# A fused gated cross-attention and mixture-of-experts block: down products of the first expert layer from rounded halves

**Trace summary.** The page is one execution under the profiler, slowest core; times in us unless marked ns, Lnnn a source line. Parts: engine busy times, 40 slices in busy tenths (PEclk is TensorE's granted clock), DMA queues, the critical chain, the costliest instruction groups (busy, mean ns, idle before and its releaser), DMA issues. The chain is left out here.

```text
span 1383.0 us, 23486 instructions
## 1 busy us (share of the span) xinstructions
PE 1207.1 (87%) x6698; PEld 1035.8 (75%) x6699; DVE 948.7 (69%) x1653; ACT 755.7 (55%) x1440; POOL 444.1 (32%) x393
## 2 busy tenths in 40 slices
PE   6988499999951599989998999999975799999996
PEld 4566388888841478867886788778765699999995
DVE  5668576666629478837883788588856567776773
ACT  2115366666623267736773677367721566666663
POOL 0001222222310045514551456155600244444442
PEclk9995599999985699999998999999975899999998
DMA  8402677676612622422242224223138432222221
GB/s 304 188 1 88 260 250 243 221 243 230 209 58 95 198 62 67 117 64 62 65 120 64 62 62 123 62 61 85 39 110 333 164 87 34 34 38 38 35 35 26
DMA packets 52306, 160.19 MB, mean 116 GB/s; under 512 B 6816, under 2 KB 24992, under 8 KB 43648
## 3 DMA queue, kind: packets, MB, share of 16 engines
q1 hardware_dynamic: 42000, 142.65, 32.7%
q0 software_dynamic: 9792, 16.52, 5.8%
q10 hardware_dynamic: 432, 0.01, 0.0%
HBM read 102.66 MB, written 21.89 MB: 90 GB/s over the span
## 5 line engine op out<-in xcount | busy, mean ns | idle before, releaser
L1448 POOL TENSOR_TENSOR p_Pr<-p_Pr,p_rden 128x1024 f32<-128x1024 f32 x128 | 242.3, 1894 | 344.2 <-DVE p_rden L1384 344.2
L768 PE MATMUL ps<-e_Ws,e_xT 128*128 128x342 f32 (+1 forms) x1488 | 309.3, 357 | 2.5 <-DVE e_xT L900 2.5
L768 PEld LDWEIGHTS ps<-e_Ws,e_xT 128*128 128x128 f32 x1488 | 250.5, 192 | 23.2 <-issue 3.2
L1335 ACT CAST p_Ph<-ps 128x512 fp32r<-128x512 f32 x256 | 138.7, 591 | 89.9 <-PE ps L1264 89.8
L1392 DVE TENSOR_TENSOR p_Pl<-ps,p_Ph 128x512 fp32r<-128x512 f32 x256 | 164.0, 682 | 14.3 <-ACT p_Ph L1335 14.0
L1379 DVE TENSOR_REDUCE p_nmax<-ps 128x1 f32<-128x1024 f32 x128 | 154.8, 1209 | 13.0 <-PE ps L1255 12.8
L906 DVE TENSOR_TENSOR e_act<-e_act,ps 128x342 f32<-128x342 f32 (+1 forms) x124 | 71.5, 576 | 116.7 <-PE ps L768 111.4
L1327 ACT ACTIVATE p_Pr<-ps,p_nmax 128x1024 f32<-128x1024 f32 x128 | 144.5, 1129 | 11.7 <-DVE p_nmax L1379 11.7
L1255 PE MATMUL ps<-p_K,p_Q 128*128 128x512 f32 x512 | 144.6, 404 | 1.7 <-DMA p_Q<-p_qHL 1.7
L1264 PEld LDWEIGHTS ps<-const,p_Pr 128*128 128x128 f32 x1024 | 116.3, 140 | 39.1 <-DVE p_Pl L1392 18.3
L1264 PE MATMUL ps<-const,p_Pr 128*128 128x128 f32 x1024 | 136.5, 275 | 10.3 <-POOL p_Pr L1448 7.8
(11 more groups left out here) (186 smaller groups left out, 1838.9 us busy)
## 6 DMA issues: line engine op xcount, KB each, us to landing
e_W<-in_We SPq DMA_DIRECT2D x46, 1024.0 KB, 5.6
W_all<-in_We SPq DMA_DIRECT2D x8, 2136.0 KB, 14.5
p_K<-p_kHL SPq DMA_DIRECT2D x64, 256.0 KB, 4.4
p_Q<-p_qHL SPq DMA_DIRECT2D x64, 256.0 KB, 4.5
W_down<-in_We SPq DMA_DIRECT2D x1, 8192.0 KB, 24.0
kv_in<-kv_t SPq DMA_DIRECT2D x3, 2048.0 KB, 10.2
normed<-t_XN SPq DMA_DIRECT2D x8, 512.0 KB, 6.5
X<-in_x SPq DMA_DIRECT2D x1, 2048.0 KB, 12.3
```

The source lines that it names most:

```text
L768: mm = pe.matmul(out, lhs(i, k), rhs(j, k), start=start and m == 0, stop=stop and m == len(parts) - 1)
L1335: act.copy(Ph[(t // 2) % 2][:, 4 * g:4 * g + 4, (t % 2) * P:(t % 2 + 1) * P], ps[:, BTA + g, :].rearrange("p (c q) -> p c q", q=P)).then_i ...
L1448: pool.tensor_tensor(Pr[t % 3][:], Pr[t % 3][:], rden[:, t:t + 1].broadcast_to([P, KEYS]), ALU.mult).then_inc(s_norm, 1)
```

**Timings so far.**

| what | before |
|---|---|
| median time of 3 runs | 1376.99 us (1373.49 to 1379.2) |
| the profiled execution's own time | 1384.9 us |
| its span | 1383.0 us |
| busy, whole span: PE, DVE, ACT, POOL | 1207.1, 948.7, 755.7, 444.1 us |
| first expert layer, 175 to 400 us, busy: PE, DVE, ACT, POOL | 224.22, 149.10, 140.02, 55.57 us |
| granted clock of TensorE in that stretch | 1.00 |
| ScalarE cast of 128x1024 (high half) | 1.05 us |
| VectorE on 128x512 from PSUM (gating) | 0.69 us |
| VectorE weighted output, 128x256 | 0.48 us |
| ScalarE idle before the high half of x, once in a slot | 1.38 us |
| float32r passes of 256 columns in the attention, start to start | 0.12 us |
| GpSimd scatter and gather of a slot, 335.36 to 339.62 us of the span | 4.26 us |

**Reference program.**

```python
x = x + jnp.tanh(g_ffn[0]) * _L0_ffn_ref(_layernorm(x, axis=-1), router_w, router_b, w1, w2)
...
    B, S, DIM, FFN, E = (4, 512, 256, 1024, 8)
    route = jax.nn.softmax(x @ router_w + router_b, axis=1)
    max_ind = jnp.argmax(route, axis=1)
    for e in range(E):
        h = x @ w1[e]
        a, g = jnp.split(h, 2, axis=1)
        y = jax.nn.silu(a) * g @ w2[e]          # w2: 8 x 1024 x 256, float32
        out = jnp.where((max_ind == e)[:, None], y, out)
    out = out * max_prob
```

**Change tried.** For the first expert layer the down product is made from float32r halves too. ScalarE rounds the unit's 128 x 1024 part of `W_down` into `Wd[..., 0, :]` (`high_down`), GpSimd subtracts that from the weights into `Wd[..., 1, :]` (`low_down`), ScalarE writes the turned activation as a high half, and VectorE makes its low half (`low_a`). For each of the four chunks TensorE runs one pass of 512 columns, the high activation against both halves of the weights, and one of 256 columns, the low activation against the high half. The two column halves of the result are added with the gate by two VectorE instructions (`weighted_y`) where there was one.

```diff
--- before.py
+++ after.py
@@ -687,7 +687,13 @@
 
             Ws = [sb(f"Ws{i}", [P, 2, DN.start], F32R) for i in range(2)]
             xT = [sb(f"xT{i}", [P, 2, KC, P], F32R) for i in range(2)]
-            aT = [sb(f"aT{i}", [P, len(cks), P]) for i in range(2)]
+            if resident:
+                aT = [sb(f"aT{i}", [P, len(cks), P]) for i in range(2)]
+            else:
+                aT = [sb(f"aT{i}", [P, 2, len(cks), P], F32R) for i in range(2)]
+                Wd = [sb(f"Wd{i}", [P, len(cks), 2, D], F32R) for i in range(2)]
+                y_part = sb("y_part", [P, D])
+                d_high, d_low, a_low, y_half = (self.sem(pre + n) for n in ("d_high", "d_low", "a_low", "y_half"))
             NX, NY = 2, 1 if resident else 2
             xin = [sb(f"xin{i}", [P, D]) for i in range(NX)]
             act_ = [sb(f"act{i}", [P, half_w]) for i in range(2)]
@@ -729,11 +735,12 @@
 
             def down(ex, j, c, cw):
 
-                if resident:
-                    rows = W[0:cw, bass.ds(ex * 2 + j % 2, 1), DN.start + c * D:DN.start + (c + 1) * D]
-                else:
-                    rows = self.W_down[0:cw, bass.ds(ex * 2 + j % 2, 1), c * D:(c + 1) * D]
+                rows = W[0:cw, bass.ds(ex * 2 + j % 2, 1), DN.start + c * D:DN.start + (c + 1) * D]
                 return rows.rearrange("p a d -> p (a d)")
+
+            def raw_down(ex, j):
+
+                return self.W_down[:, bass.ds(ex * 2 + j % 2, 1), :].rearrange("p a (c d) -> p (a c) d", d=D)
 
             def expert_of(eng, s, needed=True):
 
@@ -789,7 +796,22 @@
                             pe.wait_ge(x_low, s + 1)
                         up(j, 0, A).then_inc(A_done, 1)
 
+                    def wide_D(n, j, s):
+                        pe.wait_ge(a_low, n + 1)
+                        pe.wait_ge(d_low, n + 1)
+                        if j % 2 == 0 and not first(s, 1):
+                            pe.wait_ge(y_read, s)
+                        last = j % 2 == 1
+                        for c in range(len(cks)):
+                            pe.matmul(ps[:, BY, :], aT[j % 2][:, 0, c, :], Wd[j % 2][:, c, :, :].rearrange("p h d -> p (h d)"),
+                                      start=j % 2 == 0 and c == 0, stop=False)
+                            mm = pe.matmul(ps[:, BY, 0:D], aT[j % 2][:, 1, c, :], Wd[j % 2][:, c, 0, :],
+                                           start=False, stop=last and c == len(cks) - 1)
+                        mm.then_inc(D_done, 1)
+
                     def product_D(n, j, s):
+                        if not resident:
+                            return wide_D(n, j, s)
                         ex = expert_of(pe, s)
                         pe.wait_ge(a_ready, n + 1)
                         if j % 2 == 0 and not first(s, 1):
@@ -840,8 +862,20 @@
 
                         act.activation(act_[j % 2][:], ps[:, 2 * (j % 2), 0:half_w], ACT.Silu).then_inc(sil_ready, 1)
 
+                    def high_down(n, j, ex):
+
+                        if not first(n, 2):
+                            act.wait_ge(D_done, n - 1)
+                        act.sem_inc(self.carried, 1)
+                        act.copy(Wd[j % 2][:, :, 0, :], raw_down(ex, j)).then_inc(d_high, 1)
+
                     def copy_a(n, j):
                         act.wait_ge(a_turned, n + 1)
+                        if not resident:
+                            if not first(n, 2):
+                                act.wait_ge(D_done, n - 1)
+                            act.copy(aT[j % 2][:, 0], ps[:, BT + j % 2, :].rearrange("p (c t) -> p c t", t=P)).then_inc(a_ready, 1)
+                            return
                         if not first(n, 2):
                             act.wait_ge(D_done, n - 1)
                         full = len([1 for _, cw in cks if cw == P])
@@ -860,8 +894,11 @@
                     def unit(n, j, s):
 
                         ex_next = expert_of(act, s + 1, resident and exists(n + 2))
+                        ex_now = expert_of(act, s, not resident)
                         if not first(n, 1):
                             copy_a(n - 1, (j + 3) % 4)
+                        if not resident:
+                            high_down(n, j, ex_now)
                         if exists(n + 2):
                             nxt = (j + 2) % 4
                             if resident:
@@ -900,6 +937,11 @@
                         e.tensor_tensor(xT[par][:, 1], ps[:, BX, 0:D].rearrange("p (k t) -> p k t", k=KC),
                                         xT[par][:, 0].bitcast(F32), ALU.subtract).then_inc(x_low, 1)
 
+                    def low_a(n, j):
+                        e.wait_ge(a_ready, n + 1)
+                        e.tensor_tensor(aT[j % 2][:, 1], ps[:, BT + j % 2, :].rearrange("p (c t) -> p c t", t=P),
+                                        aT[j % 2][:, 0].bitcast(F32), ALU.subtract).then_inc(a_low, 1)
+
                     def gate(n, j):
                         e.wait_ge(G_done, n + 1)
                         e.wait_ge(sil_ready, n + 1)
@@ -910,11 +952,20 @@
                         e.wait_ge(D_done, s * 2 + 2)
                         if not first(s, NY):
                             e.wait_ge(y_out[par % NY], y_before(s, par))
-                        e.tensor_scalar(y[par % NY][:], ps[:, BY, 0:D], self.slot_gate[:, bass.ds(s, 1)], None,
-                                        ALU.mult).then_inc(y_read, 1)
+                        gate_of = self.slot_gate[:, bass.ds(s, 1)]
+                        if resident:
+                            e.tensor_scalar(y[par % NY][:], ps[:, BY, 0:D], gate_of, None, ALU.mult).then_inc(y_read, 1)
+                        else:
+                            e.tensor_scalar(y_part[:], ps[:, BY, D:], gate_of, None, ALU.mult).then_inc(y_half, 1)
+                            e.wait_ge(y_half, s + 1)
+                            e.sem_inc(self.carried, 1)
+                            e.scalar_tensor_tensor(y[par % NY][:], ps[:, BY, 0:D], gate_of, y_part[:],
+                                                   ALU.mult, ALU.add).then_inc(y_read, 1)
 
                     def unit(n, j, s):
                         ex = expert_of(e, s + 1, resident and exists(n + 2))
+                        if not resident and not first(n, 1):
+                            low_a(n - 1, (j + 3) % 4)
                         gate(n, j)
                         if exists(n + 2):
                             e.wait_ge(A_high, n + 3)
@@ -935,6 +986,8 @@
                         if n == 0:
                             low_x(0, 0)
                     every(e, unit)
+                    if not resident:
+                        low_a(units - 1, (units - 1) % 4)
                     weighted_y(slots - 1, (slots - 1) % 2)
 
                 @block.gpsimd
@@ -966,11 +1019,20 @@
                                 compute_op=ALU.add)
                         move.then_inc(y_out[u], 16)
 
+                    def low_down(n, j, ex):
+                        pool.wait_ge(d_high, n + 1)
+                        pool.sem_inc(self.carried, 1)
+                        pool.tensor_tensor(Wd[j % 2][:, :, 1, :], raw_down(ex, j), Wd[j % 2][:, :, 0, :].bitcast(F32),
+                                           ALU.subtract).then_inc(d_low, 1)
+
                     def unit(n, j, s):
+                        ex = expert_of(pool, s, not resident)
                         if j % 2 == 0 and exists(n + 2):
                             gather(s + 2, j // 2)
                         if j % 2 == 1 and not first(s, 1):
                             scatter(s - 1, (j // 2 + 1) % 2)
+                        if not resident:
+                            low_down(n, j, ex)
 
                     gather(0, 0)
                     gather(1, 1)
```

**After the run.** Run time went up by 2.5%.

The changed kernel takes 1410.88 us (median of 4 runs, 1408.66 to 1419.59) against 1378.1 us for the kernel before (median of 4 runs, 1373.49 to 1380.92): ratio 1.0253, with a 95% interval of 1.02 to 1.0306. It is 33 us slower.

A forecast was written before the change was run, and what follows sets the result against it. VectorE, held by GpSimd's subtractions, was to set the slot: 8.5 + 3.4 = 11.9 us, about 11 if it wins half. The likeliest 11.1 us, 1.0 us longer over 23 slots, gave 1400 us, range 1362 to 1422.

The forecast's parts named there:

- TensorE would gain 0.30 us a unit: First expert layer, down product: four pass pairs cost 1.42 us instead of 1.72 us, 14 us over 46 units.
- that side: VectorE not held by GpSimd, or only in idle time: kernel at 1364 us; faster by over 0.5% had chance 0.19.
- ScalarE and VectorE could carry their added work: First expert layer: ScalarE's 1.05 us cast fits its idle 1.38 us; VectorE reaches some 8.5 us a slot, below 9.46.
- GpSimd and VectorE would hold each other: First expert layer: a gather copy of 0.77 us showed GpSimd held; if both directions, subtractions hold VectorE up to 1.89 us.
- each GpSimd subtraction can hold VectorE's low halves: Both subtractions meet low halves of weights, costing VectorE 1.9 and some 1.5 us: a slot of 11.9 us.
- its terms (4.26 and twice 1.89 us, together 8.0 us): GpSimd in a first-layer slot: two new subtractions of 1.89 us each on top of 4.26 us.
- The forecast of 11.1 us a slot: First expert layer: the likeliest slot, 1.0 us longer than before, 23 us over 23 slots.
- If VectorE wins half of these meetings: Milder case of VectorE's low halves meeting GpSimd's subtractions: a slot of about 11 us instead of 11.9 us.

**Why the prediction was partly right and partly wrong.**

The main cause: the change puts two subtractions of 128x1024 a slot on GpSimd, and makes GpSimd's queue, stretched by VectorE's low halves, the longest in the first expert layer. A slot lasts 11.42 us, where TensorE set it to 10.06 us before. From the first to the last transpose of x the layer takes 247.5 us in place of 218.3 us, which is 29 of the 33 us lost. In the queue, from start to start, are two subtractions (2.34 and 2.33 us), two one-element index copies with the gap behind them (2.01 and 2.02 us) and two issues of indirect DMAs (1.53 and 1.19 us). A copy takes 1.2 us where 0.2 us is its free value: it is held by VectorE's low halves of the up weights (subtractions of 128x1024, the rounded weights from the weights). With those low halves cut to 4 of 1024 columns, the same six steps took 2.35, 1.00, 1.02, 2.41, 1.00 and 1.03 us (a wait of 1.22 us for the weighted output left out): 2.6 us of the 11.4 us are GpSimd being slowed beside VectorE, of which 2.0 us lie at the copies. Without them the queue would need 8.8 us, less than TensorE's 9.45 us. So it takes both: with one column subtracted the kernel took 1367.4 us, with the low halves of the up weights cut short 1380.42 us, with both whole 1410.88 us.

Point by point:

- That TensorE would gain 0.30 us a unit was right. A pair of passes takes 0.35 us, and with one column subtracted on GpSimd the slot was 9.45 us (forecast 9.46) and the kernel took 1367.4 us, 9.5 us under the 1376.86 us of the kernel before beside it (7 us by the ratio of 0.9951), where the forecast saving was 14 us and the forecast time for that side 1364 us (1363 by its own terms).
- That ScalarE and VectorE could carry their added work was right by the same run. VectorE's count of 8.5 us a slot agrees with the run that moved both index copies to it: a slot of 13.65 us, less 4.8 us of being held and 0.3 us for the copies, is 8.6 us.
- That GpSimd and VectorE would hold each other was right, and in both directions. The prediction read one direction from a copy that took 0.77 us instead of 0.18 us, and the other was an assumption. That 0.77 us is a median over both expert layers; in the first expert layer of the kernel before, the gather's copy took 0.30 to 0.35 us. The size that it has in the changed kernel, 1.2 us, could not be read from either. With GpSimd's subtraction replaced by fills, which read nothing, all 92 low halves took 1211 to 1228 ns, against 1623 ns in the mean in the changed kernel.
- The step that failed is "each GpSimd subtraction can hold VectorE's low halves ... one costs VectorE 1.9 us, the other some 1.5 us. A slot would then last 8.5 + 3.4 = 11.9 us": it made VectorE the engine that sets the slot. In the changed kernel VectorE was held for only 1.6 us a slot (1.91 + 1.21 + 3.32 = 6.4 us for four low halves that need 4.8), because each subtraction had already run for 1.3 or 1.6 us when a low half met it. With VectorE's low half of the activation cut to one column a chunk, 1.0 us a slot less on VectorE, the kernel stayed at 1411.91 us. What set the slot was GpSimd's queue, at 11.42 us: from 300 to 390 us VectorE was busy for 78.75 us, and GpSimd for 76.72 us, with the rest spent behind its own copies. The prediction named its terms (4.26 and twice 1.89 us, together 8.0 us) without what VectorE's holding adds to them: it had the number for a held copy in hand and used it as evidence only.
- The subtraction was sized at 1.89 us by a multiplication with a broadcast operand; it measured 2.34 us from start to start, 0.9 us a slot more. The Trainium skill, page GPSIMD Engine Reference, section "Elementwise — side-by-side cycle accounting", gives 4497 ns for a tensor_tensor of 2048 float32 columns; half of that, an estimate of 2.25 us, agrees within 4% with the 2.34 us of this case's trace.
- The forecast of 11.1 us a slot does not follow from its own terms. "If VectorE wins half of these meetings" takes half of the 3.4 us away and leaves 8.5 + 1.7 = 10.2 us, not "about 11"; so 11.1 us was a choice between 10.2 and 11.9 us.
- The time, 1410.88 us, lies 11 us above the forecast of 1400 us, the slot of 11.42 us above the 11.1 us named as the likeliest. The direction and most of the size came out right with the wrong engine as the limit, and the closeness is in part luck: VectorE's time in being held was forecast at 3.4 us and was 1.6 us, GpSimd's queue at 8.0 us and was 11.42 us. It matters for a repair: one built on the predicted limit, less work on VectorE, gained nothing (1411.91 us). One that looks only at the measured limit is no safer. Moving both index copies from GpSimd to VectorE gave 1456.45 us, since the subtractions then met VectorE's low halves in full and VectorE did become the limit, at 13.6 us a slot. With fills in place of the subtractions, the same move took the kernel from 1384.87 to 1370.61 us (a single run). In the changed kernel the held copies kept the subtractions out of the way of part of the low halves; that they did so is read from the two timelines and was not tried by itself.

The Trainium skill, page SBUF — State Buffer, section "Who interferes with whom", states that a VectorE instruction with two SBUF inputs contends with a GpSimd instruction that reads SBUF and not with one that only writes it. This case's runs agree: the 92 low halves took 1623 ns in the mean in the changed kernel, and 1228 ns at most with fills on GpSimd. The same section calls what the two engines share an exclusive lock. The VectorE instruction of 4 columns that took 1.86 us instead of 0.16 us, and went on until the subtraction beside it was over, agrees.

**What to carry to other kernels.**

Work moved to an idle GpSimd was not free here, where VectorE subtracts two SBUF tiles. In such a kernel, add up GpSimd's queue with every small instruction in it at the length of the VectorE instruction that can hold it (0.2 us became 1.2 us here, and the issue of an indirect DMA 1.0 us became up to 2.1 us), and VectorE's with every low half at its length plus the GpSimd instruction's. Then compare both sums with the engine that sets the pace. When two engines hold each other, look at which of them is never idle before easing anything: relieving one can make it hit the other harder.

**What the runs showed of the hardware that was not expected.**

- An instruction of 4 columns on VectorE took 1.86 us beside a GpSimd subtraction of 2.4 us (free: 0.16 us), and one of 4 columns on GpSimd 1.26 us beside a VectorE low half of 1.23 us (free: 0.29 us). Cutting the columns of an instruction does not cut its being held.
- A GpSimd subtraction of two whole operands, 128x1024, took 2.41 us; a multiplication of that size with one operand broadcast took 1.89 us.
- The issue of the gather's indirect DMA took 1.51 us in the changed kernel and 1.01 us with VectorE's low halves of the up weights cut short. With one column subtracted on GpSimd, the issue of the scatter fell beside two low halves and took 2.05 us in the median of 23 slots.
- The instruction that starts first by the timeline is not always the one that goes through. With the index copies on VectorE, a low half started at 335.32 us and the subtraction at 335.67 us; the subtraction took its free 2.41 us, and the low half 3.85 us in place of 1.23 us.
- With the index copies moved to VectorE, TensorE waited 2.41 us for a down product once in a slot, and the granted clock was 0.87 in the mean from 300 to 390 us, where it was 1.00 from 175 to 400 us in the changed kernel. Pairs of a 512- and a 256-column pass then started 0.64 us apart behind that wait (768 columns, 1.2 GHz) and 0.35 us apart elsewhere in the slot.
